# Order of the opening's DRAM copies, the keys' copy as one transfer, and query moves issued from ScalarE

**Profiler page.** One profiled execution on the slowest core, in us unless ns is written; L12 is line 12 of the kernel. 1 busy time (PEld: TensorE's weight loads), 2 busy tenths in 40 slices (PEclk: granted clock), 3 DMA queues, 4 the chain that ended last, 5 costly groups with the idle time before them and its releaser, 6 DMA issues. The chain is left out here.

```text
span 406.6 us, 9019 instructions; the slowest of 8 cores (396.4 to 406.6 us)
## 1 busy us (share of the span) xinstructions
PE 342.6 (84%) x3615; PEld 256.0 (63%) x3615; DVE 249.4 (61%) x455; ACT 200.0 (49%) x336; POOL 167.2 (41%) x182
## 2 busy tenths in 40 slices
PE   3978899677268899999998989995599899989997
PEld 2727678554146576767676666654365468889896
DVE  4379874796349885666564657673279944555324
ACT  1324538330137667676665646563256573445231
POOL 0048414782103739384653906060151642030235
PEclk9999999995669999999998999998699999999999
DMA  6872005679954395979578396999264521000000
GB/s 122 226 235 89 0 3 147 146 189 305 277 129 137 100 266 163 275 235 237 213 186 276 86 270 206 267 251 254 74 132 159 180 77 33 2 0 2 2 0 27
DMA packets 36613, 60.76 MB, mean 149 GB/s; under 512 B 6211, under 2 KB 23451, under 8 KB 34075
## 3 DMA queue, kind: packets, MB, share of 16 engines
q1 hardware_dynamic: 34795, 50.22, 44.6%
q0 software_dynamic: 1776, 9.96, 8.7%
HBM read 24.10 MB, written 15.99 MB: 99 GB/s over the span
## 5 line engine op out<-in xcount | busy, mean ns | idle before, releaser
L1513 DVE TENSOR_REDUCE experts_nmx<-ps 128x2 f32<-128x1024 f32 x88 | 106.8, 1220 | 78.3 <-PE ps L1315 78.2
L1427 ACT ACTIVATE experts_prob<-ps 128x1024 f32<-128x1024 f32 x88 | 90.1, 1024 | 81.5 <-PE ps L1329 81.2
L1329 PE MATMUL ps<-experts_qs,experts_ks 99*128 99x128 bf16 x704 | 56.6, 225 | 18.0 <-DMA experts_qs<-experts_nm 13.8
L1315 PE MATMUL ps<-experts_ks,experts_qs 96*128 96x512 bf16 x176 | 54.9, 395 | 12.3 <-DMA experts_qs<-experts_parts_q 6.7
L1329 PEld LDWEIGHTS ps<-experts_qs,experts_ks 99*128 99x128 bf16 x704 | 41.3, 100 | 37.2 <-issue 17.6
L1347 PE MATMUL ps<-experts_prob,experts_values 128*32 128x128 f32 x1408 | 58.2, 283 | 0.9 <-ACT experts_prob L1427 0.5
L1347 PEld LDWEIGHTS ps<-experts_prob,experts_values 128*32 128x32 f32 x1408 | 34.0, 110 | 27.5 <-issue 21.3
L128 PE MATMUL ps<-main_const 128*128 128x128 f32 x310 | 41.9, 284 | 1.2 <-PEq L972 0.6
L128 PEld LDWEIGHTS ps<-main_const 128*128 128x128 f32 x310 | 39.2, 198 | 3.6 <-issue 2.3
L1775 POOL TENSOR_TENSOR experts_nd<-experts_nd 128x128 f32<-128x128 f32 x22 | 10.1, 457 | 69.9 <-DVE experts_nd L1544 69.9
L967 POOL TENSOR_TENSOR expert_weights_w_low<-expert_weights_w_raw,expert_weights_w_high 128x1024 fp32r<-128x1024 f32 x8 | 19.8, 2480 | 40.7 <-ACT expert_weights_w_high L961 40.7
(11 more groups left out here) (295 smaller groups left out, 617.4 us busy)
## 6 DMA issues: line engine op xcount, KB each, us to landing
experts_ks<-experts_parts_k SPq DMA_DIRECT2D x48, 256.0 KB, 4.2
v_kept<-experts_values SPq DMA_DIRECT2D x8, 1024.0 KB, 7.5
k_kept<-experts_ks SPq DMA_DIRECT2D x24, 256.0 KB, 4.6
experts_qs<-experts_parts_q SPq DMA_DIRECT2D x66, 64.0 KB
expert_weights_w_raw<-in_e_kv SPq DMA_DIRECT2D x8, 512.0 KB, 6.6
experts_nd<-experts_out_sb SPq DMA_DIRECT2D x44, 64.0 KB, 3.8
expert_weights_wq<-in_e_q SPq DMA_DIRECT2D x8, 256.0 KB, 5.6
expert_weights_wo<-in_e_o SPq DMA_DIRECT2D x8, 256.0 KB, 6.4
```

Of the source, the lines that this page charges most:

```text
L1315: last = nc.tensor.matmul(pair_of("maxima", m, a)[:, j, :], qs[m % QK_DEEP][0:SPLIT_ROWS, 2 * a + j, :], ks[m % QK_DEEP][0:SPLIT_ROWS, 2 * ...
L1329: last = nc.tensor.matmul(pair_of("attend", m, a)[:, j, p * T:(p + 1) * T], ks[m % QK_DEEP][:, HC * c + h, k * P:(k + 1) * P], qs[m % QK_D ...
L1427: nc.scalar.activation(prob[:, k, :, :].rearrange("p (j h) n -> p j (h n)", j=2), pair_of("attend", m, a), ACT.Exp, scale=DH ** -0.5).then ...
L1513: nc.vector.tensor_reduce(nmx[:, 2 * a:2 * a + 2], pair_of("maxima", m, a), AX.X, ALU.max, negate=True)\
```

**Old kernel.**

| what | value |
|---|---|
| median of 3 runs | 413.62 us (411.88 to 418.65) |
| profiled execution, whole | 408.42 us |
| its span (slowest core) | 406.6 us |
| busy PE / DVE / ACT / POOL | 342.6 / 249.4 / 200.0 / 167.2 us |
| DMA moved | 60.76 MB in 36613 packets |
| stage of the experts | from about 58 to about 345 us |

**Task.**

```python
h = relu(layernorm(x @ rW1.T + rb1)); probs = softmax(h @ rW2.T + rb2)
tp, ti = top_k(probs, 2); gates = ...            # (expert, batch, token)
def expert_step(acc, params):                    # 8 experts, 16 heads of 16
    q, k, v = heads(x @ qw.T + qb_), heads(x @ kw.T + kb_), heads(x @ vw.T + vb_)
    p = softmax(q @ k.T * scale)
    return acc + ((p @ v) @ ow.T + ob_) * g, None
...
x = x + ffn0(layernorm(x)); x = x + xattn1(layernorm(x), ctx, ctx); x = x + ffn1(layernorm(x))
```

**Modification.**

`START` loses the second projection of tile 1's values to a later place, and `ranks` moves ahead of it. The key projections and moves of tile 2 and the copies of tile 1's keys and both tiles' values leave `START` and hang behind `move_max` and `maxima` of tile 0. The copy of a tile's keys reads the split parts (128 partitions) in one transfer instead of three parts of `ks` in three. ScalarE issues the three moves of the queries' high parts. The last `norm` is done wholly on VectorE, six filler matmuls of `wait_out` go, and VectorE waits for the centred scores in the second attention before `beside_turns`.

```diff
+START = [..., ("project", 1, 0), ("project", 1, 1), ("project_taken", 1, 0), ("project_taken", 1, 1)]
-         ("project_v", 1, 0), ("project_v", 1, 1), ("values_taken", 1)]
 START += [("route", 0, i) for i in range(2, ROUTE_STEPS)]
-START += [("split_k", 0, 1), ("move_k_low", 0), ("split_w", 2), ("ranks", 0), ("select", 0), ("gather", 0), ("gathered", 0),
-          ("select", 1), ("project_q", 0), ("q_taken", 0), ("split_q", 0), ("move_q_high", 0), ("move_q_low", 0),
-          ("move_k_high", 1), ("split_k", 1, 0), ("split_k", 1, 1), ("gates_made", 0), ("gather", 1), ("gathered", 1),
-          ("project_q", 1), ("project", 2, 0), ("project", 2, 1), ("project_taken", 2, 0), ("project_taken", 2, 1),
+START += [("split_k", 0, 1), ("move_k_low", 0), ("ranks", 0), ("project_v", 1, 0), ("select", 0), ("gather", 0), ("gathered", 0),
+          ("select", 1), ("project_v", 1, 1), ("project_q", 0), ("q_taken", 0), ("move_q_high", 0), ("values_taken", 1), ("split_q", 0), ("split_w", 2),
+          ("move_q_low", 0), ("move_k_high", 1), ("save_k", 0), ("split_k", 1, 0), ("split_k", 1, 1),
+          ("gates_made", 0), ("gather", 1), ("gathered", 1), ("project_q", 1),
           ("q_taken", 1), ("split_q", 1), ("move_q_high", 1), ("move_k_low", 1), ("move_q_low", 1), ("load_q", 2),
-          ("split_k", 2, 0), ("split_k", 2, 1), ("save_v", 0), ("save_k", 0), ("move_k_high", 2), ("move_k_low", 2),
-          ("save_k", 1), ("save_v", 1), ("select", 2)]
+          ("select", 2)]
 BEHIND = {
+    ("move_max", 0, 0): [("move_k_high", 2), ("save_v", 0), ("save_k", 1)],
+    ("move_max", 0, 1): [("move_k_low", 2), ("save_v", 1)],
+    ("maxima", 0, 1): [("project", 2, 0)],
+    ("maxima", 0, 2): [("project", 2, 1), ("project_taken", 2, 0), ("split_k", 2, 0)],
+    ("maxima", 0, 3): [("project_taken", 2, 1), ("split_k", 2, 1)],
...
             def save_k(r, m):
-                r.wait(*keys_moved(m))
+                r.wait(k_low, two_count(m, 1))
                 r.wait(k_saved, k_saved_count(m - 1))
-                for g in range(KEPT):
-                    sp.dma_start(kept[g::KEPT, :], ks[m % QK_DEEP][g:SPLIT_ROWS:len(K_PARTS), :, :].rearrange("r h n -> r (h n)"))\
-                        .then_inc(k_saved, 16)
+                sp.dma_start(kept.rearrange("(a r) (h n) -> (r h) a n", a=NPARTS, h=HC), parts_k[m % 2][:].rearrange("p a c n -> p a (c n)"))\
+                    .then_inc(k_saved, 16)
...
             def project_taken(r, m, c):
...
                     r.wait(*keys_moved(m - 2))
+                    r.wait(k_saved, k_saved_count(m - 2))
...
+            def move_q_high(r, m):          # on ScalarE, before on SyncE
+                if m >= QK_DEEP:
+                    r.wait(scores, step_count(m - QK_DEEP, STEPS - 1))
+                r.wait(q_raw, m + 1)
+                move_parts(act, qs[m % QK_DEEP], parts_q, Q_PARTS, False, q_moved)
...
             def wait_out(r, *_):
-                keep_busy(nc, t, 5, 16)
+                keep_busy(nc, t, 5, 10)
```

More of the change, by code:

```diff
@@ L45 @@
 MAX_ROWS = SPLIT_ROWS + NPARTS
-KEPT = 3
-K_SOURCE = [K_PARTS.index(part) for part in K_PARTS]
 def bcast(ap, axis, n):
@@ L658, in _ @@
                     if i == tiles - 1:
+                        dve.wait_ge(centred, tiles)
                         beside_turns()
@@ L829 @@
          ("route", 0, 0), ("route", 0, 1), ("project_taken", 0, 1), ("move_k_high", 0), ("project_v", 0, 1), ("values_taken", 0),
-         ("project", 1, 0), ("project", 1, 1), ("project_taken", 1, 0), ("project_taken", 1, 1),
-         ("project_v", 1, 0), ("project_v", 1, 1), ("values_taken", 1)]
+         ("project", 1, 0), ("project", 1, 1), ("project_taken", 1, 0), ("project_taken", 1, 1)]
 START += [("route", 0, i) for i in range(2, ROUTE_STEPS)]
-START += [("split_k", 0, 1), ("move_k_low", 0), ("split_w", 2), ("ranks", 0), ("select", 0), ("gather", 0), ("gathered", 0),
-          ("select", 1), ("project_q", 0), ("q_taken", 0), ("split_q", 0), ("move_q_high", 0), ("move_q_low", 0),
-          ("move_k_high", 1), ("split_k", 1, 0), ("split_k", 1, 1), ("gates_made", 0), ("gather", 1), ("gathered", 1),
-          ("project_q", 1), ("project", 2, 0), ("project", 2, 1), ("project_taken", 2, 0), ("project_taken", 2, 1),
+START += [("split_k", 0, 1), ("move_k_low", 0), ("ranks", 0), ("project_v", 1, 0), ("select", 0), ("gather", 0), ("gathered", 0),
+          ("select", 1), ("project_v", 1, 1), ("project_q", 0), ("q_taken", 0), ("move_q_high", 0), ("values_taken", 1), ("split_q", 0), ("split_w", 2),
+          ("move_q_low", 0), ("move_k_high", 1), ("save_k", 0), ("split_k", 1, 0), ("split_k", 1, 1),
+          ("gates_made", 0), ("gather", 1), ("gathered", 1), ("project_q", 1),
           ("q_taken", 1), ("split_q", 1), ("move_q_high", 1), ("move_k_low", 1), ("move_q_low", 1), ("load_q", 2),
-          ("split_k", 2, 0), ("split_k", 2, 1), ("save_v", 0), ("save_k", 0), ("move_k_high", 2), ("move_k_low", 2),
-          ("save_k", 1), ("save_v", 1), ("select", 2)]
+          ("select", 2)]
 ON_VECTOR = [(1, 0)]
+LAST_NORM = (M - 1, KC - 1)
 BEHIND = {
+    ("move_max", 0, 0): [("move_k_high", 2), ("save_v", 0), ("save_k", 1)],
[3 more added lines that the diff above has]
+    ("maxima", 0, 3): [("project_taken", 2, 1), ("split_k", 2, 1)],
     ("maxima", 0, 5): [("gates", 0), ("gates_kept", 0)],
@@ L996, in expert_stage @@
         V_WIDTH = 2 * TK * D
-        k_kept = nc.dram_tensor("k_kept", (E * DH * KEPT, HE * S), BF16, kind="Internal").ap()
+        k_kept = nc.dram_tensor("k_kept", (E * DH * NPARTS, HE * S), BF16, kind="Internal").ap()
         y_kept = nc.dram_tensor("y_kept", (E * T, D), F32, kind="Internal").ap()
@@ L1052, in expert_stage @@
         misc_count = lambda *step: MISC_AT[step] + 1
-        k_saved_count = lambda m: 16 * KEPT * (m + 1)
+        k_saved_count = lambda m: 16 * (m + 1)
         v_saved_count = lambda m: 16 * (m + 1)
@@ L1083, in expert_stage, with move_parts @@
         block = stack.enter_context(nc.Block())
+        def move_parts(queue, dst, parts, order, low, semaphore):
+            for part, g in sorted((part, g) for g, part in enumerate(order)):
+                if (part > 0) == low:
+                    queue.dma_start(dst[g:SPLIT_ROWS:len(order), :, :], parts[:, part, :, :]).then_inc(semaphore, 16)
         @block.sync
         def _(sp):
[L1087 to L1091, removed]
             def move_k_high(r, m):
@@ L1096, in move_k_high, with move_q_low @@
                     r.wait(scores, step_count(m - QK_DEEP, STEPS - 1))
-                    r.wait(k_saved, k_saved_count(m - QK_DEEP))
                 r.wait(k_raw, two_count(m, 1))
-                move_parts(ks[m % QK_DEEP], parts_k[m % 2], K_PARTS, False, k_moved[m % 2])
+                move_parts(sp, ks[m % QK_DEEP], parts_k[m % 2], K_PARTS, False, k_moved[m % 2])
             def move_k_low(r, m):
                 r.wait(k_low, two_count(m, 1))
-                move_parts(ks[m % QK_DEEP], parts_k[m % 2], K_PARTS, True, k_moved[m % 2])
-            def move_q_high(r, m):
+                move_parts(sp, ks[m % QK_DEEP], parts_k[m % 2], K_PARTS, True, k_moved[m % 2])
+            def move_q_low(r, m):
                 if m >= QK_DEEP:
                     r.wait(scores, step_count(m - QK_DEEP, STEPS - 1))
-                r.wait(q_raw, m + 1)
-                move_parts(qs[m % QK_DEEP], parts_q, Q_PARTS, False, q_moved)
-            def move_q_low(r, m):
                 r.wait(q_low, m + 1)
-                move_parts(qs[m % QK_DEEP], parts_q, Q_PARTS, True, q_moved)
+                move_parts(sp, qs[m % QK_DEEP], parts_q, Q_PARTS, True, q_moved)
             def move_max(r, m, c):
@@ L1120, in save_k @@
             def save_k(r, m):
-                r.wait(*keys_moved(m))
+                r.wait(k_low, two_count(m, 1))
                 r.wait(k_saved, k_saved_count(m - 1))
-                kept = k_kept[m * DH * KEPT:(m + 1) * DH * KEPT, :]
-                for g in range(KEPT):
-                    sp.dma_start(kept[g::KEPT, :], ks[m % QK_DEEP][g:SPLIT_ROWS:len(K_PARTS), :, :].rearrange("r h n -> r (h n)"))\
-                        .then_inc(k_saved, 16)
+                kept = k_kept[m * DH * NPARTS:(m + 1) * DH * NPARTS, :]
+                sp.dma_start(kept.rearrange("(a r) (h n) -> (r h) a n", a=NPARTS, h=HC), parts_k[m % 2][:].rearrange("p a c n -> p a (c n)"))\
+                    .then_inc(k_saved, 16)
             def save_v(r, m):
@@ L1176, in _ @@
             Rounds(sp, {"move_k_high": move_k_high, "move_k_low": move_k_low,
-                        "move_q_high": move_q_high, "move_q_low": move_q_low, "move_max": move_max, "save_k": save_k, "save_v": save_v, "save_y": save_y,
+                        "move_q_low": move_q_low, "move_max": move_max, "save_k": save_k, "save_v": save_v, "save_y": save_y,
                         "move_out": move_out, "load_kv": load_kv, "load_q": load_q, "load_o": load_o, "load_w1": load_w1})
@@ L1504, in _ @@
```

(17 more changed lines are left out.)

**Predicted.** The prediction took SyncE's order of issues to bound the experts' opening. Its terms, -14.4 - 1.5 + 4 + 1 + 1 - 1, were summed to about -11 us, giving 402.5 us, range 395 to 410.

**Effect.** Change in run time: -4.5%.

The changed kernel takes 394.03 us (392.0 to 396.78, 4 runs) against 413.15 us (411.88 to 418.65). The ratio is 0.9551, 95% interval 0.9470 to 0.9633: faster, by 18.6 us at the ratio. The profiled execution took 392.0 us with a span of 390.2 us, against 408.42 and 406.6 us.

What follows compares the result with a forecast made beforehand.

Steps and rivals of the forecast that it cites:

- the opening: Experts' start, up to the first attend step: claimed bound by SyncE's order of issues, with 14.4 us to gain.
- The rows' move first: Opening: first tile's maxima, in SBUF at 94.2 us, could be issued at about 94 instead of 108.6, gaining 14.4 us.
- Ranking ahead of the value projection: Opening: ranking earlier hides a wait of 1.0 us and one like it, gaining about 1.5 us.
- Key projections between the maxima: Opening: key projections placed between the maxima steps cost 1 us.
- The copies pushed behind: First rounds: copies run beside them, and second half's maxima queue behind about 2.5 MB; 4 us given back.
- ScalarE's issues: Three issues on ScalarE, 1.8 us for each of 11 tiles, mostly hidden; charged as a 1 us cost.
- The rival that I named: Every round: ScalarE's issues delay an exponential, 20 us in all, about 422 us; slower by over 2% had chance 0.05.
- Single copy, last norm and filler: Single copy of keys, last norm and shorter filler: together a gain of at most 1 us.
- ScalarE's term: The 1 us cost charged for ScalarE taking over three issues per tile.

**Why the prediction was right and wrong.**

The direction and the mechanism of the opening were right; the size was not, and one term had the wrong sign. I forecast 402.5 us (395 to 410), a gain of 11; the kernel took 394.03, a gain of 18.6 us at the ratio, just below the range.

**The main cause** of the measured gain is that the first rows of maxima no longer stand behind the key moves and copies in SyncE's list. They waited 14.4 us to be issued (made at 94.2 us, issued at 108.6), and TensorE stood idle for 10.45 us; after the change its first attend step does not wait for them, and the first exponential comes 10.2 us sooner behind the rows. The new order of steps alone, put on the kernel before, gained 6.8 us at the ratio, and 7.9 us in the mean span of the eight cores (403.9 to 396.0). With the key moves and copies put ahead of the rows again in the changed kernel, TensorE waited 3.6 us for them and the mean span grew by 7.6 us (the time by 12.0 at the ratios, of which the slowest core's scatter is a part).

**The second cause**, of nearly the same size, is that ScalarE issues half of the query moves. Putting them back on SyncE cost 7.0 us in mean span (6.6 at the ratios), and doing only that to the kernel before gained 6.1 us (8.6 at the ratio). **The third** is the tail, 2.3 us in its stage on every core. In mean span the first done alone, the second done alone and the third undone come to 7.9, 6.1 and 3.3 us, together 17.3, where the changed kernel's 386.3 us lie 15.5 to 17.6 below the kernel before on the two chips.

Step by step:

- *The rows' move first gains 14.4 us.* Mechanism right, size too large by some 2 us: the first exponential comes 10.2 us sooner (22.4 to 12.2 us behind the rows) and the next stage is 1.8 us shorter at full clock. I had taken the delay of an issue for the delay of the work. The bound was TensorE's idle time ahead of that step, 10.45 us, since its other work comes first anyway.
- *Ranking ahead of the value projection gains 1.5 us.* Right: both value projections of tile 1 now stand behind the ranking, and the gather starts 13.9 us behind the copy of the masks instead of 15.3.
- *Key projections between the maxima cost 1 us.* Under-sized by some 3 us. From the first maxima step to the rows of maxima it is 14.4 us instead of 10.2 (82.06 to 96.41 and 83.80 to 93.97). ScalarE now waits 4.16 us ahead of taking tile 2's keys, because the single copy reads the buffer that they are written to. That wait does not bound alone: with the keys copied in three transfers, which has no such wait, the stage from the masks to the rows stayed at 38.4 us against 38.6 (35.7 before).
- *The copies pushed behind give back 4 us.* Over-sized: from the first to the eighth copy of outputs it is 80.1 us against 79.1. DMA was at 0.87 where it had been at 0.09, and TensorE's one wait for a move there was 1.49 us.
- *ScalarE's issues cost 1 us.* This is the step that failed, with the wrong sign: they gained 6 to 9 us. I priced 1.8 us per tile on the engine that took them over and put the relief of the one that lost them at nothing. In each round SyncE issues six query moves in some 4.0 us ahead of the key moves; with three of them in 1.9 us the last key moves go out 2.1 us earlier. TensorE had waited for those moves ahead of the maxima steps, 1.8 to 4.0 us in all where SyncE issues everything, and waits 0.4 us or less where ScalarE issues half. A further 2.8 us lie in the stage to the second outputs, 15.2 us with the queries on SyncE and 12.4 without: there two VectorE instructions ran beside a GpSimd instruction (2.53 us instead of 0.47), TensorE waited 2.23 us for VectorE and then ran at a clock of 0.69. Whether that belongs to the issues or to chance stays open, and so does the rest of the 6 to 9 us. The rival that I named, an exponential delayed in every round and about 422 us, did not come: the rounds became shorter.
- *Single copy, last norm and filler give at most 1 us.* The copy gave none (394.2 us with three transfers again). The tail gave 2.3 us on every core. The diff had a wait of VectorE for the centred scores that I left without a price; it took the collision off the second centring, 3.02 to 1.04 us.

Without ScalarE's term I had added up 12 us of gain, and the stages give about 10.5 for the same steps. That they agree so nearly is luck in part: the errors of 2 to 3 us in four terms cancel.

The Trainium skill, page "DMA: Bandwidth & Descriptors", section "Issuing engines are not separate DMA queues", says that starting DMAs on several engines saves only the sequencer's time to initiate them, since all run on the same DMA engines. This case's traces agree, and show what that time can be worth: some 0.6 us an issue, and 6 to 7 us of mean span, where one engine's list had held every move.

The Trainium skill, page "SBUF — State Buffer", section "Who interferes with whom", says that a VectorE instruction with two SBUF inputs contends with a GpSimd instruction that reads SBUF. The trace agrees: 3.02 us in the company of such an instruction, 1.04 us without.

**What to carry to other kernels.**

When one engine issues nearly all DMAs, read its list as a program of its own: find the transfer that a compute engine waits for, see what stands ahead of it, and put copies that nobody reads soon behind it. The gain is bounded by the waiting engine's idle time at that place and by what a lower clock costs behind it, not by how long the issue was late. Before moving issues to another engine, price both sides: the time that the new one spends, and how much earlier every later entry of the old one's list goes out. Where the profile names no releaser for a wait, look for another instruction that waits for the same transfer and see whether the two start together.

**What the runs showed of the hardware.**

- TensorE's granted clock fell where TensorE waited for data. In the kernel before, from the rows of maxima to the first exponential, it was busy 11.3 of 22.0 us and the clock was 0.58, near the lower of its two levels (1.2 of 2.4 GHz); the 9.4 us behind that, with no idle time at all, still ran at 0.73. After the change it was busy 9.6 of 12.0 us at 0.72, and the next stage ran at 1.00. So the wait removed there also gave 1.8 us back behind it.
- Most cores meet a stretch at the lower clock among the late tiles, and which core meets it changes from run to run (the page of the kernel before has such a slice too, at 0.6 from 285 to 295 us). Windows of the changed kernel from outputs 10 to 16, first on core 1:

```profile
218.79:284.93 66.14, 57.49 (x744) 39.53 (x742) 39.71 (x61) 34.49 (x58) 23.91 (x33) 0.90 0.81 216
```

and on core 3, which meets none:

```profile
214.46:270.09 55.63, 52.95 (x746) 36.83 (x744) 40.33 (x62) 34.22 (x58) 23.91 (x33) 1.00 0.92 257
```

  Core 1 had waited 2.9 us for queries and 2.9 us for rows of maxima there, and took 10.5 us longer than core 3. The slowest core sets the time, so the time moves by more than any stage's median does: 18.6 us at the ratio, against 15 in the table. What starts these stretches, and whether the change makes them rarer, stays open.
- An instruction of VectorE or GpSimd became longer beside one of the other, in two places, and in both the one that had started first kept its length. Two VectorE selections of 128x128 f32 took 2.53 us when they started 0.1 us behind a GpSimd instruction of 2.35 us, and 0.47 us when they ended ahead of it. A GpSimd subtraction took 3.02 us when it started 0.16 us behind a VectorE subtraction of 2.28 us, and 1.04 us without it.
